# Third attention of a four-layer kernel: two maxima in a row on VectorE, two exps in a row on ScalarE, both banks of a step evicted by one engine

### Which function is being tuned?

```python
q = split_heads(queries @ Wq + bq)
k = split_heads(keys @ Wk + bk)
v = split_heads(values @ Wv + bv)
scores = jnp.einsum('bhqd,bhkd->bhqk', q, k) / jnp.sqrt(jnp.float32(HD))
scores = jnp.where(mask, jnp.float32(-1000000000000000.0), scores)
attn = jax.nn.softmax(scores, axis=-1)
ctx = jnp.einsum('bhqk,bhkd->bhqd', attn, v)
ctx = ctx.transpose(0, 2, 1, 3).reshape(b, sq, d)
return ctx @ Wo + bo
```

### Which lines change?

It acts on L2 alone, since L0 and L3 take these branches already and the second attention has no pairs. VectorE now evicts both banks of an even step, and ScalarE both banks of an odd one; before, ScalarE evicted the first bank of every step and VectorE the second. VectorE does both maxima of the next pair ahead of the evictions, and ScalarE both exps; before, the second came between the two evictions.

```diff
     def banks_of(self, engine, s):
 
-        if self.parted:
+        if self.packed:
             return (0, 1) if (s % 2 == 0) == (engine == "dve") else ()
         return (0,) if engine == "act" else (1,)
 
...
                             if more:
                                 exps(ph, (2 * i + 2) % steps, 2 * i + 2)
-                                if not att.mask:
-                                    exps(ph, (2 * i + 3) % steps, 2 * i + 3)
+                                exps(ph, (2 * i + 3) % steps, 2 * i + 3)
                             takes_at(i, 0)
                             evacuate(ph, 2 * i)
                             casts_at(i, 0)
-                            if more and att.mask:
-                                exps(ph, (2 * i + 3) % steps, 2 * i + 3)
                             takes_at(i, 1)
                             evacuate(ph, 2 * i + 1)
                             casts_at(i, 1)
...
                             if more:
                                 maxes(ph, after, 2 * i + 2, bb)
-                                if not att.mask:
-                                    maxes(ph, after + 1, 2 * i + 3, bb)
+                                maxes(ph, after + 1, 2 * i + 3, bb)
                             if i == pairs // 2 - 1 and kind != "first":
                                 normalise(count(ph, 2, 0), fills_before(att, ph, names.index(("R1",)) + 1))
                             if i == pairs - 1:
                                 normalise(count(ph, 2, 1), fills_before(att, ph, names.index(("R0",)) + 1))
                             takes_at(i, 0)
                             evacuate(ph, 2 * i)
-                            if more and att.mask:
-                                maxes(ph, after + 1, 2 * i + 3, bb)
                             takes_at(i, 1)
                             evacuate(ph, 2 * i + 1)
                             takes_at(i, 2)
```

### Where does the old version spend its time?

One profiled execution on the slowest core, in us unless ns is written; L12 is line 12 of the kernel. 1 busy time (PEld: TensorE's weight loads), 2 busy tenths in 40 slices (PEclk: granted clock), 3 DMA queues, 4 the chain that ended last, 5 costly groups with the idle time before them and its releaser, 6 DMA issues. The chain is left out here.

```text
span 2457.4 us, 41183 instructions
## 1 busy us (share of the span) xinstructions
PE 2084.0 (85%) x14394; PEld 1584.6 (64%) x14395; DVE 1253.7 (51%) x2357; ACT 966.8 (39%) x1760; POOL 319.7 (13%) x360
## 2 busy tenths in 40 slices
PE   5999999998897796589898864489999994988964
PEld 3777777776786365456665543367777773788964
DVE  5565556553223345477777752266666664421111
ACT  3544545452333123256665621255555553110100
POOL 1111111112002000001100001111121112200002
PEclk9999999999999998789999976699999996999987
DMA  2400000004425200000000002211111101402232
GB/s 68 128 10 10 10 10 10 10 10 166 144 90 154 105 1 3 29 9 1 11 10 1 3 1 94 92 39 33 36 32 34 45 24 64 164 5 96 99 114 64
DMA packets 80812, 124.45 MB, mean 51 GB/s; under 512 B 10794, under 2 KB 62002, under 8 KB 77234
## 3 DMA queue, kind: packets, MB, share of 16 engines
q1 hardware_dynamic: 63832, 100.34, 12.4%
q10 hardware_dynamic: 13056, 12.59, 1.5%
q0 software_dynamic: 3840, 10.49, 1.3%
HBM read 91.27 MB, written 32.11 MB: 50 GB/s over the span
## 5 line engine op out<-in xcount | busy, mean ns | idle before, releaser
L682 PE MATMUL psum<-ident,L_prob 128*128 128x128 f32 x3136 | 422.6, 278 | 36.9 <-ACT L_probT L885 30.5
L682 PEld LDWEIGHTS psum<-ident,L_prob 128*128 128x128 f32 x3136 | 352.6, 142 | 139.1 <-issue 68.7
L953 DVE TENSOR_REDUCE L_negmax<-psum 128x1 f32<-128x1024 f32 x256 | 301.6, 1220 | 255.3 <-PE psum L641 255.3
L823 ACT ACTIVATE L_prob<-psum,L_negmax 128x1024 f32<-128x1024 f32 x256 | 283.5, 1111 | 289.8 <-DVE L_negmax L953 289.8
L656 PE MATMUL psum<-L_probT,L_V 128*64 128x256 f32 (+2 forms) x3200 | 349.3, 390 | 6.2 <-ACT L_probT L885 6.2
L641 PE MATMUL psum<-L_K,L_Q 64*128 64x512 f32 (+1 forms) x2048 | 293.4, 415 | 15.5 <-ACT L_prob L823 7.8
L1104 DVE COPY L_probT<-psum 128x512 f32<-128x512 f32 x392 | 258.2, 686 | 86.6 <-PE psum L682 82.8
L656 PEld LDWEIGHTS psum<-L_probT,L_V 128*64 128x64 f32 (+2 forms) x3200 | 188.6, 131 | 148.2 <-issue 67.5
L885 ACT COPY L_probT<-psum 128x512 f32<-128x512 f32 x392 | 214.9, 581 | 167.1 <-PE psum L682 167.1
L641 PEld LDWEIGHTS psum<-L_K,L_Q 64*128 64x128 f32 (+1 forms) x2048 | 179.8, 186 | 77.8 <-issue 29.8
L823 ACT ACTIVATE L_prob<-L_prob,L_negmax 128x1024 f32<-128x1024 f32 x128 | 147.1, 1149 | 161.1 <-DVE L_negmax L973 155.4
(11 more groups left out here) (333 smaller groups left out, 2667.5 us busy)
## 6 DMA issues: line engine op xcount, KB each, us to landing
L3f_up_sb<-in_L3f_up SPq DMA_DIRECT2D x8, 1888.0 KB
k_ahead<-ahead_stage ACTq DMA_DIRECT2D x32, 256.0 KB, 5.3
L0f_up_sb<-in_L0f_up SPq DMA_DIRECT2D x8, 1024.0 KB
L_k_raw<-k_ahead SPq DMA_DIRECT2D x16, 512.0 KB, 3.4
L3f_down_sb<-in_L3f_down SPq DMA_DIRECT2D x8, 944.0 KB
v_ahead<-ahead_stage ACTq DMA_DIRECT2D x16, 256.0 KB, 4.4
L_mraw<-in_L_mask SPq DMA_DIRECT2D x2, 2048.0 KB, 10.3
L_V<-v_ahead SPq DMA_DIRECT2D x16, 256.0 KB, 2.6
```

Source lines behind the costliest of these rows:

```text
L682: last = nc.tensor.transpose(TR[i][:, j * P:(j + 1) * P], prob[:, s % att.probs, kt * P:(kt + 1) * P], ident[:])
L823: nc.scalar.activation(prob[:, s % att.probs, :], src, ACT.Exp, bias=negmax[:, s:s + 1], accum_out=sums[:, s:s + 1]).then_inc(prob_ready, 1)
L953: nc.vector.tensor_reduce(negmax[:, s:s + 1], SPAN[s % 2], AX_X, ALU.max, negate=True).then_inc(max_ready, 1)
```

### How fast was the old version?

| what | value |
|---|---|
| time, median of 3 runs | 2471.51 us (2470.83 to 2471.78) |
| profiled execution: time, span | 2459.19 us, 2457.4 us |
| L2's maxima (L969, 128 of them), first to last | 1042.2 to 1430.9 us |
| busy in the stretch 1200 to 1300 us | PE 90.20, DVE 75.47, ACT 61.40 us, granted clock 1.00 |
| eight pairs on end, start of scores to start of scores | 1200.18 to 1248.66 us |
| one normalisation of an output (L1037) | 0.43 us |
| one eviction of values or output (L1014, L1021) | 0.69 us |
| one projection on TensorE (L580 or L590, 4 matmuls) | 1.88 us |

### Faster or slower?

The edit cost 1.2% of the run time.

| | before | after |
|---|---|---|
| time, median | 2471.65 us (2470.83 to 2475.78) | 2500.68 us (2498.84 to 2501.98) |
| profiled execution's span | 2457.4 us | 2500.1 us |
| L2's maxima, first to last | 1042.2 to 1430.9 us: 388.7 | 1054.2 to 1473.5 us: 419.3 |

The ratio is 1.0124, 95% interval 1.0106 to 1.0142: 29 us slower. L2 alone took 30.6 us more (419.3 less 388.7).

The account below looks back on a forecast made before the run. A loop through three engines bounds each third-attention pair: 1.43 + 2.84 + 1.28 + 0.14 + about half of 1.00 makes 6.19 us, 0.37 more. Eight phases add some 20 us: 2491 us, range 2479 to 2503.

Parts of the forecast that it names:

- a loop through the engines, not TensorE's work, sets the pace: Third attention: scores, maxima, evictions, transposes, next scores bound a pair, 6.19 us after; TensorE's own work fits below.
- the old loop: Before, 5.82 us a pair: scores, one maximum, exp, ScalarE's eviction of the even step's first bank, odd transposes, next scores.
- the exp and ScalarE's eviction leave the loop: Third attention's pairs: the change takes both out and puts a second maximum and both of VectorE's evictions in.
- the projections hide none of it: Third attention: TensorE's work with a projection (scores, values product, 16 transposes, 1.88 us) fits below the loop, hiding nothing.
- the normalisation costs in full: In two of eight pairs a phase, the normalisation (0.43 us) comes ahead of the evictions and so in the loop.
- 20 us forecast: Third attention: a phase becomes about 51 us against 48.5, so eight phases take some 20 us more.
- the two maxima with their negations: Term of the new loop on VectorE: 1.42 us each, so 2.84 us.
- two of 6.7: Two pairs a phase where a transpose of reciprocals waits for a bank VectorE empties a little later, some 6.7 us.
- The strongest way to the other side: Third attention: second maximum hides behind projections, half of TensorE's 10% idle goes, kernel 2452 us; chance of faster 0.06.

### Why was the prediction right, and which term was too small?

**The main cause.** The kernel became 29 us slower (2471.65 to 2500.68 us) because two masked maxima now run on VectorE between a pair's scores and VectorE's evictions of the even step, and TensorE cannot transpose the odd step, nor go on to the next scores, before those evictions. A plain pair of steps went from 5.80 to 6.32 us. With only the second maximum put back behind the evictions, plain pairs fell to 5.74 us, and the kernel to 2485.2 us, which is 0.6% above before in place of 1.2%; what stayed lay at the middle and the start of a phase (7.2 and 8.3 us or more, for 6.13 and 6.64 before), where that kernel is held up by other waits. With both maxima left ahead of the evictions but both small negations moved behind them, the stretch that they fill was cut from 2.97 to 2.59 us, plain pairs from 6.32 to 5.94 us, and the kernel to 2476.4 us.

**That a loop through the engines, not TensorE's work, sets the pace: right for the kernel after, and only just for the one before.** Nothing was added to any engine and TensorE's matmuls were busy 90% both times, yet in 300 us VectorE did 90 maxima instead of 99. In the new order a plain pair takes 6.32 us, and TensorE's own work in it is 5.74, as the kernel with the second maximum put back shows, where TensorE has no wait in such a pair. Before, the same pair took 5.80 to 5.82 us, so the old loop stood no more than 0.08 us above TensorE's own work there. TensorE's idle time lay mostly in other pairs of the phase: the last one alone had a wait of 1.58 us. The page on PSUM — Partial Sum Buffer of the Trainium skill, section Engine vs sequencer instructions, states that VectorE's and ScalarE's queues are strictly first in, first out; the trace agrees, since the even step's transposes ended at 1232.76 and VectorE's eviction began at 1233.92, behind the second maximum.

**That the exp and ScalarE's eviction leave the loop: right.** With both negations moved behind both maxima, the first exp started 1.0 us later, and pairs were shorter, not longer. With the banks shared out as before but the new order kept, both came back into the loop, together with the second maximum: 7.34 us a pair, 2567.7 us for the kernel in one run.

**That the projections hide none of it: right.** Pairs with a projection on TensorE take 6.32 us too, for the projection (1232.59 to 1234.47) ends before the odd transposes are let go (1234.76).

**That the normalisation costs in full: right.** It stands ahead of the evictions in two of eight pairs, and these took 6.73 us. With the normalisation moved behind the evictions, they took 6.31 us, and the kernel 2488.1 us.

**The size: 20 us forecast, 29 measured.** The term that was too small is the two maxima with their negations, put at 2.84 us (twice 1.42, about the time from a maximum's start to the end of its negation). They took 2.97 us: 1.61 from the first maximum's start to the second's, which comes 0.19 us after the first negation's end, and 1.36 from there to the eviction. This made a plain pair 6.32 us and not 6.19. The forecast was also rounded down: four pairs of 6.19, two of 6.62 with the normalisation and two of 6.7 are 51.4 us a phase and not 51, which is 3 us over eight phases. At full clock a phase of eight pairs took 52.5 us (6.91, 6.32, 6.30, 6.73, 6.40, 6.32, 6.76, 6.73) against 48.4 before. In the profiles the six inner phases together took 294.6 us before and 321.6 after. Of these 27 us some 24 are pairs at full clock, where 15 had been forecast; the other 3 are the clock's, below. The first and last phase, with fewer projections, gave the remaining 3 to 4 us of L2's 30.6.

**A second term was left out: TensorE's clock.** Over 1100 to 1400 us its granted clock was 1.00 before and 0.95 after. In the last pair of a phase there is no projection to do, and the normalisation lengthens the wait. TensorE sat idle 2.40 us ahead of the odd transposes, and right after that the clock fell to the lower of its two levels (1.2 and not 2.4 GHz). The timeline of the kernel after shows it:

```profile
1214.79 1.17 PE L682 MATMUL psum<-ident,L_prob 128*128 128x128 f32 x8 [2.40 <-DVE L_probT L1098]
...
1215.89 1.59 PE L641 MATMUL psum<-L_K,L_Q 32*128 32x512 f32 x8
...
1217.41 1.94 PE L656 MATMUL psum<-L_probT,L_V 128*32 128x256 f32 x16
```

The windows of the same stretch:

```profile
1216.00:1218.00 2.00, 2.00 (x16) 1.02 (x20) 0.44 (x2) 0.58 (x2) 0.40 (x1) 0.62 0.01 4
1218.00:1220.00 2.00, 2.00 (x20) 0.96 (x13) 1.78 (x4) 0.70 (x1) 0.00 (x0) 0.52 0.00 0
1220.00:1222.00 2.00, 1.85 (x13) 1.43 (x12) 1.93 (x5) 1.64 (x4) 0.00 (x0) 1.00 0.00 0
```

A values product that takes 1.07 us took 1.94. The page TensorE: Matmul & The Clock Gate of the Trainium skill, Part 1, states that TensorE's clock is halved when the engine has been idle and comes back with activity; the trace agrees. The other waits of 2.40 to 2.42 us in this place, five in all besides this one, were each followed by a stretch at a granted clock of 0.50. In the kernel before the same pair had an idle time of 1.58 us, and the clock stayed at 1.00.

The length of one wait alone does not decide it. Two phase starts of the kernel before took 8.47 us and not 6.64, since VectorE stood still for 2.70 us ahead of a small reciprocal, for a reason that the profile does not show, and TensorE then waited 2.84 us. The clock stayed at 1.00 there:

```profile
1195.21 0.20 DVE L1030 RECIPROCAL L_recip<-L_sums 128x8 f32<-128x8 f32 x1 [2.70 <-issue]
...
1198.96 1.07 PE L682 MATMUL psum<-ident,L_prob 128*128 128x128 f32 x8 [2.84 <-ACT L_probT L885]
```

```profile
1196.00:1198.00 2.00, 0.11 (x1) 0.00 (x0) 1.93 (x5) 0.90 (x1) 0.00 (x0) 1.00 0.00 0
```

In the six inner phases, what starts and ends took above their usual length adds up to 6.7 us after, all of it with the clock lowered, and to 3.9 before, none of it with the clock lowered. So the clock cost some 6.7 us in the execution that was profiled, and the difference between the two kernels came out at 3 us mainly because two stalls of another kind were in the one before. This is read from the two traces; no run changed the clock alone.

**The strongest way to the other side** was that half of TensorE's 10% idle time would go. It did not happen: over 300 us TensorE's waits grew from 26.9 to 30.6 us, and in the new order all of them stand ahead of transposes that wait for VectorE's evictions.

### What carries over to other kernels?

When engines wait on one another in turn, write down the loop from one start of the bottleneck's work to the next, in program order of each engine, and sum the durations; busy shares don't show what reordering does. Grouping like operations (two maxima, then two evictions) puts all of the first group ahead of the first result that another engine waits for. It can be free only where that engine has enough work of its own to cover the longer loop, and here 5.74 us of work did not cover 6.32. A small operation between two large ones can cost more than its own length (a negation of 0.15 us moved the next maximum from 1.15 to 1.61 us), so try it behind the second. And when work is shared out anew, look at the places where a whole half has to be done, since there the last engine's share counts in series.

### What did the runs show that was not expected?

Two masked maxima with nothing between them started 1.15 us apart, less than the 1.22 us that one takes in the records. With the first one's negation between them they started 1.61 us apart, though the negation itself takes 0.15 us. With the two small operations held back until both maxima were done, the kernel took 2476.4 us and not 2500.7. In the one execution profiled a pair is 0.38 us shorter, which is 24 us over 64 pairs. That execution took 2488.85 us and is the slowest of the ten: its L2 has the granted clock at 0.94 over 1100 to 1400 us, so that a part of the gain is missing in it. The page VectorE: DVE Perf Modes of the Trainium skill, section Two Vector instructions with no wait between them, states that a held instruction starts only when every earlier VectorE instruction has finished; the trace agrees, if the second maximum is one that is not held, since it starts before the first has ended in the records. In the kernel after, the negation has to wait for the maximum whose result it reads, and the second maximum starts 0.19 us behind the negation's end; what fills these 0.19 us no run shows. Nor does any run show what held VectorE for 2.70 us at two phase starts of the kernel before.
